# A gelu layer with a low-rank term: bias added on the way out of PSUM instead of seeded into it, and part of the residual on GpSimd

### What does this kernel compute?

```python
# x: 128 x 64 x 256, u = v = fside (128 x 256 x 16), b = cond (128 x 1 x 256)
z1 = einsum('bfi,bir->bfr', x, v) / 256
z  = einsum('bfr,bor->bfo', z1, u) / 16
y  = einsum('bfi,oi->bfo', x, W) + fc_bias + z + b
out = x + gelu(y, approximate=False)
```

### Which lines change?

Only the five units of the last round are still seeded. For the other 28, the first product starts its bank afresh, and TensorE waits only for the bank to be drained. DVE drains each unit: it adds the bias while moving PSUM to one of four new SBUF tiles `h`. ScalarE does gelu there in place. The residual is added from `h`: of even units by DVE, of odd units (up to unit 27) by GpSimd, which takes them up after the two copies of the next round's `z`. The residual additions of the even units stand behind the drains and one split in DVE's order. The last round's gelu goes from PSUM to `h`, and DVE adds its residuals. Stores wait for both engines' counts.

```diff
+        h = [sb(f"h{s}", [P, BANK], F32) for s in range(HR)]          # HR = 4
+        def by_pool(u):
+            return u % 2 == 1 and u < 4 * (K - 1)
...
             def store(g):
-                sp.wait_ge(added, 2 * (g + 1))
+                for u in (2 * g, 2 * g + 1):
+                    wait_added(sp, u)
...
             for k in range(K):                                        # GpSimd
                 pool.wait_ge(z_ready, k + 1)
...
                 (the two copies of z)
+                if k >= 1:
+                    pool.wait_ge(z_crossed, 2 * (k + 1))
+                    for u in (4 * k - 3, 4 * k - 1):
+                        pool.wait_ge(gelu_done, u + 1)
+                        nc.gpsimd.tensor_tensor(x_unit(u), h_of(u), x_unit(u), ALU.add).then_inc(added_by_pool, 1)
...
             def gelu(u):                                              # ScalarE
+                if u < SEEDED:                                        # SEEDED = 28
+                    act.wait_ge(drained, u + 1)
+                    nc.scalar.activation(h_of(u), h_of(u), ACT.Gelu).then_inc(gelu_done, 1)
                 else:
+                    wait_added(act, u - HR)
                     act.wait_ge(y_done, u + 1)
-                nc.scalar.activation(y_of(u), y_of(u), ACT.Gelu).then_inc(gelu_done, 1)
+                    nc.scalar.activation(h_of(u), y_of(u), ACT.Gelu).then_inc(gelu_done, 1)
...
             for c in range(C):
                 split_w(c)
                 split_x_unit(c)
             split_x_unit(2)
-            split_x_unit(3)
-            seed(2)
-            seed(3)
-            split_x_unit(4)
-            split_x_unit(5)
-            seed(4)
-            seed(5)
-            seed(6)
-            for u in range(6, 8):
+            for u in range(3, 8):
                 split_x_unit(u)
             split_x(4)
             for k in range(K - 1):
                 for n in range(2):
                     gelu(4 * k + n)
-                seed(4 * k + 7)
+                    if k == K - 2:
+                        seed(UNITS - 2 + n)
                 if 1 <= k <= K - 3:
                     split_x(2 * k + 4)
-                gelu(4 * k + 2)
-                if k == K - 2:
-                    seed(4 * k + 8)
-                gelu(4 * k + 3)
+                for n in range(2, 4):
+                    gelu(4 * k + n)
                 if k <= K - 3:
                     split_x(2 * k + 5)
-                    for u in (4 * k + 8, 4 * k + 9, 4 * k + 10):
+                if k == K - 3:
+                    for u in range(SEEDED, UNITS - 2):
                         seed(u)
...
+            def drain(u):                                             # DVE
+                dve.wait_ge(bias_ready, 1)
+                dve.wait_ge(y_done, u + 1)
+                if u >= HR:
+                    wait_added(dve, u - HR)
+                nc.vector.tensor_tensor(by_sample(h_of(u)), by_sample(y_of(u)), bias_of(u),
+                                        ALU.add).then_inc(drained, 1)
...
-                nc.vector.tensor_tensor(x, y_of(u), x, ALU.add).then_inc(added, 1)
+                nc.vector.tensor_tensor(x, h_of(u), x, ALU.add).then_inc(added, 1)
...
                 mask_z(k + 1)
-                (add_bias of units 0 and 1 where k == 0)
-                for n in range(2):
-                    add_residual(4 * k + n)
+                for n in range(4):
+                    drain(4 * k + n)
                 if 2 * k + 4 < G:
                     split_x(2 * k + 4)
-                for n in range(2, 4):
-                    add_residual(4 * k + n)
+                add_residual(4 * k)
+                add_residual(4 * k + 2)
                 if 2 * k + 5 < G:
                     split_x(2 * k + 5)
...
-            def wait_seed(u):                                         # TensorE
-                if u >= LATE_BIAS:                                    # LATE_BIAS = 2
-                    pe.wait_ge(seeded, u - LATE_BIAS + 1)
+            def wait_bank(u):
+                if u >= SEEDED:
+                    pe.wait_ge(seeded, u - SEEDED + 1)
+                elif u >= BANKS:
+                    pe.wait_ge(drained, u - BANKS + 1)
```

More of the change, by code:

```diff
@@ L29 @@
 BANKS = 7
-LATE_BIAS = 2
+HR = 4
+SEEDED = 4 * (K - 1)
 SCALE = 1.0 / (D * R)
@@ L86, in low_rank_layer @@
         bias_ready = sem("bias_ready")
-        opened = sem("opened")
         w_hi_ready = sem("w_hi_ready")
@@ L97, in low_rank_layer @@
         y_done = sem("y_done")
-        bias_added = sem("bias_added")
+        drained = sem("drained")
         gelu_done = sem("gelu_done")
         added = sem("added")
+        added_by_pool = sem("added_by_pool")
         def x_of(g):
@@ L129, in by_sample, with h_of, units_added, wait_added @@
             return ap.rearrange("p (b f) -> p b f", f=F)
+        def h_of(u):
+            _, lo, hi = unit_of(u)
+            return h[u % HR][:, lo:hi]
+        def by_pool(u):
+            return u % 2 == 1 and u < 4 * (K - 1)
+        def units_added(engine_is_pool, u):
+            return sum(by_pool(n) == engine_is_pool for n in range(u + 1))
+        def wait_added(engine, u):
+            if by_pool(u):
+                engine.wait_ge(added_by_pool, units_added(True, u))
+            else:
+                engine.wait_ge(added, units_added(False, u))
         block = ctx.enter_context(nc.Block())
@@ L164, in _ @@
                 at = unit % 2 * BANK
-                sp.wait_ge(added, u + 1)
+                wait_added(sp, u)
                 sp.dma_start(out[LAST, :, at + lo:at + hi], x_unit(unit, lo, hi)).then_inc(part_stored, 16)
@@ L185, in _ @@
                 ALU.add).then_inc(bias_ready, 1)
+            pool.wait_ge(bias_ready, 1)
             for k in range(K):
                 pool.wait_ge(z_ready, k + 1)
+                if k >= 2:
+                    pool.wait_ge(added_by_pool, 2 * (k - 1))
                 for half in range(2):
@@ L213, in seed @@
             def seed(u):
[L214 to L218, removed]
+                act.wait_ge(bias_ready, 1)
+                act.wait_ge(drained, u - BANKS + 1)
                 nc.scalar.copy(by_sample(y_of(u)), bias_of(u)).then_inc(seeded, 1)
             def gelu(u):
-                if u < LATE_BIAS:
-                    act.wait_ge(bias_added, u + 1)
+                if u < SEEDED:
+                    act.wait_ge(drained, u + 1)
+                    nc.scalar.activation(h_of(u), h_of(u), ACT.Gelu).then_inc(gelu_done, 1)
                 else:
+                    wait_added(act, u - HR)
                     act.wait_ge(y_done, u + 1)
-                nc.scalar.activation(y_of(u), y_of(u), ACT.Gelu).then_inc(gelu_done, 1)
+                    nc.scalar.activation(h_of(u), y_of(u), ACT.Gelu).then_inc(gelu_done, 1)
             for c in range(C):
@@ L245, in _ @@
                     gelu(4 * k + n)
-                seed(4 * k + 7)
+                    if k == K - 2:
+                        seed(UNITS - 2 + n)
                 if 1 <= k <= K - 3:
                     split_x(2 * k + 4)
-                gelu(4 * k + 2)
-                if k == K - 2:
-                    seed(4 * k + 8)
-                gelu(4 * k + 3)
+                for n in range(2, 4):
+                    gelu(4 * k + n)
                 if k <= K - 3:
                     split_x(2 * k + 5)
-                    for u in (4 * k + 8, 4 * k + 9, 4 * k + 10):
+                if k == K - 3:
+                    for u in range(SEEDED, UNITS - 2):
                         seed(u)
-            for u in range(4 * (K - 1), UNITS):
+            for u in range(SEEDED, UNITS):
                 gelu(u)
@@ L284, in mask_z @@
                                         ALU.mult).then_inc(z_ready, 1)
-            def add_bias(u):
+            def drain(u):
+                dve.wait_ge(bias_ready, 1)
                 dve.wait_ge(y_done, u + 1)
-                nc.vector.tensor_tensor(by_sample(y_of(u)), by_sample(y_of(u)), bias_of(u),
-                                        ALU.add).then_inc(bias_added, 1)
+                if u >= HR:
+                    wait_added(dve, u - HR)
+                nc.vector.tensor_tensor(by_sample(h_of(u)), by_sample(y_of(u)), bias_of(u),
+                                        ALU.add).then_inc(drained, 1)
             def add_residual(u):
@@ L317, in _ @@
                 mask_z(k + 1)
-                if k == 0:
-                    for u in range(LATE_BIAS):
-                        add_bias(u)
-                for n in range(2):
-                    add_residual(4 * k + n)
+                for n in range(4):
+                    drain(4 * k + n)
                 if 2 * k + 4 < G:
                     split_x(2 * k + 4)
-                for n in range(2, 4):
-                    add_residual(4 * k + n)
+                add_residual(4 * k)
+                add_residual(4 * k + 2)
                 if 2 * k + 5 < G:
@@ L341, in main_pass @@
```

(11 more changed lines are left out.)

### Where does the old version spend its time?

One profiled execution on the slowest core, in us unless ns is written; L12 is line 12 of the kernel. 1 busy time (PEld: TensorE's weight loads), 2 busy tenths in 40 slices (PEclk: granted clock), 3 DMA queues, 4 the chain that ended last, 5 costly groups with the idle time before them and its releaser, 6 DMA issues.

```text
span 72.4 us, 1760 instructions
## 1 busy us (share of the span) xinstructions
PE 67.0 (92%) x715; PEld 50.3 (70%) x715; DVE 46.4 (64%) x70; ACT 51.1 (71%) x88; POOL 8.9 (12%) x24
## 2 busy tenths in 40 slices
PE   3999899999999999999999999999999999999900
PEld 1316486778768887778687886888788868878800
DVE  3229771839995589375965399258937596574830
ACT  0758999056997899189937996589928992775520
POOL 3004100840004000400022000400040002200000
PEclk9999999999999999999999999999999999999999
DMA  0999999999999999999999899727060707037494
GB/s 0 227 392 371 377 368 397 421 404 424 413 399 421 409 425 418 413 435 402 336 360 309 347 343 370 286 79 276 34 256 0 285 14 290 0 161 290 186 383 140
DMA packets 7063, 21.47 MB, mean 297 GB/s; under 512 B 784, under 2 KB 2448, under 8 KB 7056
## 3 DMA queue, kind: packets, MB, share of 16 engines
q1 hardware_dynamic: 6768, 21.11, 76.1%
q10 hardware_dynamic: 288, 0.26, 1.0%
HBM read 12.98 MB, written 8.39 MB: 295 GB/s over the span
## 4 chain that ended last, share of the span: by engine, by line
PE 84%; DMA 6%; SPq 2%; ACT 2%; issue 1%; DVE 1%; ACTq 0%
PE py L340 60%; PE py L412 12%; PE pz L395 11%; DMA raw<-packed 6%; SPq L137 2%; ACT py L219 1%; ACT x_hi L206 1%; SPq L145 1%; DVE raw L294 1%; ACT py L226 1%; ACTq L218 0%
## 5 line engine op out<-in xcount | busy, mean ns | idle before, releaser
L294 DVE TENSOR_TENSOR raw<-py,raw 128x512 f32<-128x512 f32 (+1 forms) x33 | 20.8, 669 | 9.1 <-ACT py L226 9.0
L340 PE MATMUL py<-x_hi,w_hi 128*128 128x512 f32 (+1 forms) x64 | 26.2, 410 | 0.4 <-ACT py L219 0.4
L226 ACT ACTIVATE py<-py 128x512 f32<-128x512 f32 (+1 forms) x33 | 17.5, 559 | 10.5 <-PE py L412 8.8
L340 PE MATMUL py<-x_lo,w_hi 128*128 128x512 f32 (+1 forms) x64 | 24.8, 387 | 0.0
L340 PE MATMUL py<-x_hi,w_lo 128*128 128x512 f32 (+1 forms) x64 | 24.5, 383 | 0.0
L275 DVE TENSOR_TENSOR x_lo<-raw,x_hi 128x1024 fp32r<-128x1024 f32 x12 | 14.6, 1220 | 5.5 <-ACT x_hi L211 5.5
L219 ACT COPY py<-bias 128x512 f32<-128x512 f32 (+1 forms) x31 | 16.7, 571 | 1.8 <-DVE raw L294 1.8
L340 PEld LDWEIGHTS py<-x_hi,w_hi 128*128 128x128 f32 x64 | 12.0, 188 | 4.6 <-ACT py L219 1.0
L211 ACT CAST x_hi<-raw 128x1024 fp32r<-128x1024 f32 x12 | 12.5, 1043 | 2.5 <-DMA raw<-packed 2.5
L340 PEld LDWEIGHTS py<-x_hi,w_lo 128*128 128x128 f32 x64 | 12.0, 188 | 2.7 <-issue 0.2
L340 PEld LDWEIGHTS py<-x_lo,w_hi 128*128 128x128 f32 x64 | 12.0, 188 | 2.1
(11 more groups left out here) (18 smaller groups left out, 9.2 us busy)
## 6 DMA issues: line engine op xcount, KB each, us to landing
raw<-packed SPq DMA_DIRECT2D x12, 768.0 KB, 8.4
outT<-raw SPq DMA_DIRECT2D x15, 512.0 KB, 5.1
raw<-packed SPq DMA_DIRECT2D x8, 256.0 KB, 4.5
raw<-packed SPq DMA_DIRECT2D x8, 128.0 KB, 4.8
w_raw<-wT ACTq DMA_DIRECT2D x2, 128.0 KB, 3.9
outT<-raw SPq DMA_DIRECT2D x1, 256.0 KB, 2.4
outT<-raw SPq DMA_DIRECT2D x2, 128.0 KB, 2.4
cond_fc<-bias_in SPq DMA_DIRECT2D x1, 129.0 KB, 4.2
```

The lines of the kernel that those rows point to most:

```text
L226: nc.scalar.activation(y_of(u), y_of(u), ACT.Gelu).then_inc(gelu_done, 1)
L294: nc.vector.tensor_tensor(x, y_of(u), x, ALU.add).then_inc(added, 1)
L340: return nc.tensor.matmul(y_of(u), w[:, c, o * P:(o + 1) * P], x[g % XR][:, c * BANK + lo:c * BANK + hi], start=u < LATE_BIAS and (n, c) = ...
```

### What were the times without the change?

| | |
|---|---|
| median of 3 runs | 74.16 us (74.11 to 74.58) |
| profiled execution: its time, its span | 74.39 us, 72.4 us |
| TensorE matmul busy | 67.0 us, 92% |
| ScalarE busy | 51.1 us, 71% |
| DVE busy | 46.4 us, 64% |
| GpSimd busy | 8.9 us, 12% |
| chain that ended last, TensorE's share | 84% |
| granted TensorE clock, all slices | 0.9 or more |
| seeds by ScalarE, 31 | 16.7 us busy |
| masks by DVE, mean of one | 424 ns |
| TensorE's waits for a seed | 0.4 us, once |

### Faster or slower?

Change in run time: +5.8%.

The changed kernel takes 78.48 us (median of 6 runs, 78.31 to 79.41) against 74.31 us before in the same runs: ratio 1.058, 95% interval 1.054 to 1.062. It is 4.2 us slower.

What follows compares the result with a forecast made beforehand. The prediction took TensorE to bound the kernel, at 7.81 us a round. From 74.16 us it took off 0.53 for the lost wait, giving 73.63, and allowed 0.15 for GpSimd at the end: 73.8 us, range 73.3 to 75.3.

Steps and rivals of the forecast that it cites:

- TensorE bounds this kernel: Middle rounds: TensorE's matmuls run without a wait, period 7.81 us, so other engines' gains are worth nothing by themselves.
- one wait of 0.53 us goes: Start of unit 2: without the ScalarE seed, its first matmul starts at 7.74 us instead of 8.27.
- The 0.53 us should carry to the end: From unit 2 to the end: nothing behind has slack, so 74.16 us becomes 73.63.
- A round holds 6.75 us of DVE work of 7.81, so it fits: DVE per round: drains 2.58, residuals 1.29, splits 2.46, mask 0.42 us, against 5.5 before; results needed 2.5 to 3.5 us later.
- The way to a slower kernel: Each round: GpSimd's two additions hold DVE over 1.06 us, delaying last drains and seeds; about 75.4 us; slower chance 0.3.
- GpSimd is slower than DVE at the end, 0.15 us: At the end, GpSimd adds two units more slowly than DVE and the stores wait in order; 0.15 us allowed.

### Why was the prediction wrong?

The main cause: while GpSimd adds residuals, which it reads from SBUF, DVE's operations with two SBUF inputs (the residuals and the splits of x) stand still, 1.34 us a round: 2.36 - 1.28 for two residuals and 1.48 - 1.22 for a split. With that DVE needs 8.14 us a round where TensorE needs 7.82, falls behind, and starts its last drains 3.1 us behind their banks; the last seeds come behind them, and TensorE waits 2.9 us in all for these. What shows it is the kernel in which GpSimd's additions are replaced by memsets of about the same length at the same places (the residual of these units is left out): it took 74.15 us instead of 78.48, with two of DVE's residuals at 1.29 us.

The Trainium skill, page "SBUF — State Buffer", section "SBUF: two separate sides", says that a port pair is shared between the two engines as "an exclusive lock, not a bandwidth split", and that a DVE operation with two SBUF inputs takes part in it only against a GpSimd operation that reads SBUF. The traces agree on both: a stall lasts to the end of the other engine's operation (a residual of 0.68 us that was held up ends 0.55 us behind the GpSimd addition), and the memset, which reads nothing, stalled nothing.

Point by point:

- TensorE bounds this kernel, so what the other engines gain is worth nothing, and one wait of 0.53 us goes. The wait did go: unit 2 followed unit 1 after 0.23 us instead of 0.76. ScalarE's 12.3 us of saved work brought nothing that shows: with all residuals on DVE and no stall, the time was 74.11 us, 0.3% under before. TensorE bounds the kernel only as long as DVE keeps up with its 7.82 us a round.
- The 0.53 us should carry to the end. Mis-sized. With DVE adding all residuals, one of them in the wait for ScalarE's cast, the last residual ended 0.53 us earlier than before, but the time was 74.11 us, 0.3% under before (interval 0.0 to 0.6%), about 0.2 us. The rest was lost in the last stores, which took 2.7 us from issue to landing instead of 2.4. In that trace the stores were bunched, with the DMA engines full from 66 to 70 us; that this is why was not tested.
- A round holds 6.75 us of DVE work of 7.81, so it fits. This step failed. The sum took each duration from rows in which GpSimd was idle, and left the collision out as a side case. It belonged in the sum: without GpSimd's reads a round takes DVE 6.8 us (the memset kernel), and 6.8 + 1.34 = 8.14. That 6.75 is so near to 6.8 is luck: the instructions alone take 6.3, as each starts a little before the one ahead of it has ended, and the other 0.51 is a wait for ScalarE's cast, which the sum did not have.
- The way to a slower kernel, which had a chance of 0.3: if GpSimd holds DVE for over 1.06 us in each round, DVE falls behind, the last drains and seeds come late, TensorE waits, and the time is 75.4 us. The course was right in each of its parts: the stall was 1.34 us, and TensorE waited 0.56 and 2.32 us for the last seeds. The price was too small: 75.4 is 1.6 over the forecast of 73.8, which five rounds at 0.32 make up alone. It has nothing for round 0, in which TensorE works through three units instead of four and needs only 6.46 us: DVE's 8.15 us put it 1.7 us behind in that round alone, and five rounds at 0.32 added 1.6. The last drains start 3.2 us later than in the memset kernel, DVE ends 3.6 us later (in the last seven residuals two more additions collide), and the times differ by 4.3 us; of the rest, 0.5 us lies in the last stores, as the span ends 3.5 us behind DVE's end instead of 3.0.
- GpSimd is slower than DVE at the end, 0.15 us. The slowness of GpSimd by itself costs nothing that shows here: the memset kept it about as slow, and the time, 74.15 us, was that of the kernel in which DVE adds all residuals, one of them in the wait for the cast (74.11).

Could DVE have been overloaded by the drains alone? No: with GpSimd's additions given to DVE, and one residual moved into the wait for the cast, its period was 7.41 us and the time 74.11 us. Without that move its period was 8.01 us and the time 76.26, still 2.2 us faster than with GpSimd's help, although in its trace TensorE, behind a wait of 1.78 us, had a granted clock of 0.53 and 0.62 for some 4 us and took 1.6 us longer for its last work than at 1.00. GpSimd took two residuals off DVE, 1.2 us a round, and held it up for 1.34.

Moving one of DVE's residuals into the wait for the cast while GpSimd still added did nothing (78.65 us): the wait had been hiding part of a GpSimd addition, and once it was filled the stall grew from 1.34 to 1.93 us a round (1.54 + 1.75 for two residuals less 2 x 0.68).

### What carries over to other kernels?

Work handed from DVE to GpSimd is not free of DVE when both read SBUF: price GpSimd's full duration against every two-input SBUF operation that DVE has in that stretch, and set the sum against the period of the engine that bounds. If DVE's sum is 6.8 of 7.8 us, a stall of 1.3 us a round turns an engine off the critical path into the bound one, and the short first round here added as much lag as the five behind it. Operations that read one input from PSUM went on undisturbed beside GpSimd's copies (four drains in 2.47 us, 2.48 with hardly any copy beside them) and in the 0.38 us by which its first addition met them, so that is the work to try beside GpSimd.

### What was not expected of the hardware?

- A stalled operation counts as busy in the profile: a DVE residual of 128x512 shows up to 1784 ns, against a median of 679, and DVE's busy time is 62.5 us where the memset kernel, with the same DVE instructions, has 53.6. The 81% busy are not 81% work; the mean of an operation against its mean elsewhere tells it.
- The two engines took turns: after a GpSimd addition a waiting DVE operation ran, and the next GpSimd addition waited for its end (2.19 us for one that takes about 1.3).
- An addition of 128x512 took 1.27 to 1.30 us on GpSimd where little was in its way, and 0.68 on DVE. The Trainium skill, page "GPSIMD Engine Reference", section "4.1 Engine selection", says that GpSimd is about twice as slow for two inputs, and the trace agrees.
